# Value products of two attention layers in halves of 64 partitions, without a doubled copy of the input, in a decoder layer on eight cores

### What does this kernel compute?

```python
def attention(xq, xk, Wq, Wk, Wv, Wo):            # 16 heads, Dh = 8, S = 64, D = 128
    q, k, v = heads(xq @ Wq), heads(xk @ Wk), heads(xk @ Wv)
    p = softmax(einsum('bhqd,bhkd->bhqk', q, k) / sqrt(8))
    return merge(einsum('bhqk,bhkd->bhqd', p, v)) @ Wo
x = layernorm(x + attention(x, x, ...))            # "A" in the kernel
x = layernorm(x + attention(x, ctx, ...))          # "B", with biases
x = layernorm(x + experts(x))                      # 2 of 8 experts, relu, capacity 10
```

### What was edited?

`dup` and its two kinds of copies go. Each value product of a sequence becomes two: the input's 64 keys are the weights, and 64 of the 128 columns of the value matrix (those of the heads of half `j`) are streamed, to partitions 64j to 64j+63. The result has 64 columns per sequence instead of 128, and ScalarE reads all of them. Six of the seven products of constants at the start go. The step lists of all four engines are changed as well.

```diff
-        dup = [sb(f"dup{n}", [P, NB, 2, SEQ]) for n in (A, B)]
...
-        V_ps = [bank(1, 3), bank(0, 3)]
+        V_ps = [bank(1, 3)[:, 0:TOK], bank(0, 3)[:, 0:TOK]]
...
-            def twice_self(p):
-
-                pool.wait_ge(keys_done_in if p == 0 else queries_done_in, 16)
-                V.tensor_copy(dup[A][:, 2 * p:2 * p + 2], x[p].rearrange("p (b k) -> p b k", b=2).unsqueeze(2).broadcast_to([P, 2, 2, SEQ])).then_inc(dup_self, 1)
-
-            def twice_cross():
-                pool.wait_ge(cross_done_in, 16)
-                V.tensor_copy(dup[B][:], context.rearrange("p (b k) -> p b k", b=NB).unsqueeze(2).broadcast_to([P, NB, 2, SEQ])).then_inc(dup_cross, 1)
...
@@ GpSimd @@
-            twice_self(0)
-            twice_self(1)
             clear_query_bias()
+            clear_sums()
+            clear_maxima()
             clear_self_values()
-            clear_maxima()
             selectors()
-            clear_sums()
+            constants()
+            mask_key_bias()
+            centring()
+            clip(0)
             clear_cross_values()
-            mask_key_bias()
-            constants()
-            clip(0)
-            twice_cross()
-            centring()
+            clear_experts()
+            cast_before()
             clip(1)
             add_output_bias(0)
-            clear_experts()
-            cast_before()
             add_output_bias(1)
...
@@ ScalarE @@
-                    src = V_ps[n][r].rearrange("p (s j i v) -> p s j i v", j=2, i=2, v=DH)[:, :, j]
+                    src = V_ps[n][r].rearrange("p (s i v) -> p s i v", i=2, v=DH)
...
             one_over_sigma(A, 0)
+            values(B)
             log_sums(A, 1)
             invert(A, 1)
-            values(B)
-            router()
             squares(A, 1)
-            head_router()
             log_variance(A, 1)
             one_over_sigma(A, 1)
+            router()
             turned_max(B, 0)
+            head_router()
...
@@ TensorE @@
+            def half_values(n, b, keys):
+
+                for j in range(2):
+                    last = mm(V_ps[n][SEQ * j:SEQ * j + SEQ, SEQ * b:SEQ * b + SEQ].rearrange("k (g w) -> k g w", g=GROUPS), keys,
+                              wv[n].rearrange("p (g j w) -> p g j w", g=GROUPS, j=2)[:, :, j], start=True, stop=True, skip_group_check=True)
+                return last
...
-                pe.wait_ge(dup_self, 2)
+                pe.wait_ge(keys_done_in, 16)
+                pe.wait_ge(queries_done_in, 16)
                 for b in range(NB):
-                    last = mm(V_ps[A][:, D * b:D * b + D], dup[A][:, b].rearrange("p t k -> p (t k)"), wv[A], start=True, stop=True)
+                    last = half_values(A, b, x[b // 2][:, SEQ * (b % 2):SEQ * (b % 2) + SEQ])
...
-                pe.wait_ge(dup_cross, 1)
                 pe.wait_ge(ont_ready, 1)
                 for b in range(NB):
-                    last = mm(V_ps[B][:, D * b:D * b + D], dup[B][:, b].rearrange("p t k -> p (t k)"), wv[B], start=True, stop=True)
+                    last = half_values(B, b, context[:, SEQ * b:SEQ * b + SEQ])
...
             pe.wait_ge(busy_ready, 1)
-            keep_clock(bank(1, 2), 2)
-            keep_clock(bank(1, 1), 1)
-            keep_clock(bank(0, 0), 1)
             keep_clock(bank(0, 2), 1)
-            keep_clock(bank(1, 1), 2)
             keys_self(0)
             queries_self(0)
+            queries_self(1)
+            scores(A, 0)
             keys_self(1)
-            scores(A, 0)
             values_self()
             turn_max(A, 0)
-            queries_self(1)
             less_max(A, 0)
             scores(A, 1)
             keys_cross()
...
             project_out(A, 0)
+            spread_squares(0)
             values_cross()
-            spread_squares(0)
+            query_bias(0)
             sum_probs(A, 1)
             weigh_values(A, 1)
-            query_bias(0)
             queries_cross(0)
             residual(A, 1)
             project_out(A, 1)
+            spread_squares(1)
+            scores(B, 0)
             router()
-            scores(B, 0)
-            head_router()
-            spread_squares(1)
             query_bias(1)
             turn_max(B, 0)
+            head_router()
             queries_cross(1)
...
@@ VectorE @@
+            sums_of_heads()
+            output_moments(A)
             queries_self(0)
-            output_moments(A)
             row_max(A, 0)
             output_mean(A)
             queries_self(1)
-            sums_of_heads()
             clip(0)
...
```

More of the change, by code:

```diff
@@ L187, in decoder_kernel @@
         b1_in, bq_in, bq_clear, out_done = sem("b1_in"), sem("bq_in"), sem("bq_clear"), sem("out_done")
-        dup_self, dup_cross = sem("dup_self"), sem("dup_cross")
         busy_ready, ones_filled, max_clear, values_clear, experts_clear, ones_set, before_cast, centre_ready, wst_ready, wmv_ready, wo_ready = (
@@ L477, in _ @@
             log_sums(B, 0)
+            turned_max(B, 1)
             invert(B, 0)
-            turned_max(B, 1)
             exponentials(B, 1, 0)
@@ L486, in _ @@
             invert(B, 1)
+            router_exponentials(0)
             dispatched(0)
-            router_exponentials(0)
             squares(B, 1)
@@ L491, in _ @@
             one_over_sigma(B, 1)
+            turned_gates(0)
+            dispatched(1)
             turned_hidden(0, 0)
+            turned_hidden(0, 1)
             router_exponentials(1)
[L494 to L497, removed]
             turned_hidden(1, 0)
             turned_hidden(1, 1)
+            turned_gates(1)
             log_variance(LAST, 0)
@@ L802, in _ @@
             turn_max(B, 1)
+            residual(B, 0)
             route_residual(0)
-            residual(B, 0)
+            less_max(B, 1)
             route(0)
-            less_max(B, 1)
-            queue_places(0)
             project_out(B, 0)
             sum_probs(B, 1)
+            queue_places(0)
             weigh_values(B, 1)
@@ L812, in _ @@
             dispatch(0)
+            project_out(B, 1)
             route_residual(1)
             residual(LAST, 0)
-            project_out(B, 1)
             route(1)
@@ L818, in _ @@
             up(0, 1)
+            queue_places(1)
+            residual(LAST, 1)
+            turn_gates(0)
             turn_hidden(0, 0)
-            residual(LAST, 1)
-            queue_places(1)
-            turn_gates(0)
+            dispatch(1)
             turn_hidden(0, 1)
-            dispatch(1)
+            up(1, 0)
             down(0, 0)
-            up(1, 0)
             up(1, 1)
+            down(0, 1)
+            turn_hidden(1, 0)
+            turn_hidden(1, 1)
+            combine(0, 0)
             turn_gates(1)
[L829 to L832, removed]
             down(1, 0)
@@ L960, in _ @@
             queries_self(1)
-            sums_of_heads()
             clip(0)
             row_max(A, 1)
-            output_moments(B)
             centre_output(A)
             normalise(A, 0)
+            output_moments(B)
             clip(1)
@@ L970, in _ @@
             queries_cross(0)
+            scale_rows(A, 1)
+            row_max(B, 0)
             output_mean(B)
-            row_max(B, 0)
-            scale_rows(A, 1)
+            centre_output(B)
             queries_cross(1)
@@ L978, in _ @@
             find_best(0)
-            centre_output(B)
             choices(0)
-            slots(0)
             scale_rows(B, 0)
             negate_best(0)
+            slots(0)
             normalise(B, 1)
             sort_logits(1)
+            find_best(1)
             invert_sum(0)
-            find_best(1)
+            gates(0)
+            negate_best(1)
+            scale_rows(B, 1)
             choices(1)
-            gates(0)
             keep_hidden(0, 0)
-            scale_rows(B, 1)
+            slots(1)
             keep_hidden(0, 1)
-            slots(1)
-            negate_best(1)
+            keep_hidden(1, 0)
+            keep_result(0, 0)
+            keep_hidden(1, 1)
             invert_sum(1)
             gates(1)
-            keep_result(0, 0)
-            keep_hidden(1, 0)
-            keep_hidden(1, 1)
             keep_result(0, 1)
```

### What does the profiler show before the change?

The page is one execution under the profiler, slowest core; times in us unless marked ns, Lnnn a source line. Parts: engine busy times, 40 slices in busy tenths (PEclk is TensorE's granted clock), DMA queues, the critical chain, the costliest instruction groups (busy, mean ns, idle before and its releaser), DMA issues.

```text
span 45.7 us, 1596 instructions; the slowest of 8 cores (45.0 to 45.7 us)
## 1 busy us (share of the span) xinstructions
PE 39.3 (86%) x663; PEld 30.8 (67%) x663; DVE 19.1 (42%) x57; ACT 21.1 (46%) x64; POOL 10.2 (22%) x25
## 2 busy tenths in 40 slices
PE   0999899789999999995998997999999999998000
PEld 0237598578978989982886885972688268986000
DVE  1000405641952215357309352627944580227810
ACT  0910640088397849416284259583089028200600
POOL 1009998005910506901400000003003000000000
PEclk9999999999999999999999999999999999999995
DMA  0499688656647967288539984630000000000021
GB/s 0 59 302 123 238 187 131 186 204 140 273 90 212 258 158 287 47 316 298 240 93 301 169 308 111 280 158 11 7 14 0 0 0 0 14 0 0 0 74 40
DMA packets 2457, 6.09 MB, mean 133 GB/s; under 512 B 273, under 2 KB 1042, under 8 KB 2450
## 3 DMA queue, kind: packets, MB, share of 16 engines
q1 hardware_dynamic: 2162, 5.79, 44.5%
q10 hardware_dynamic: 288, 0.20, 1.4%
HBM read 5.86 MB, written 0.13 MB: 131 GB/s over the span
## 4 chain that ended last, share of the span: by engine, by line
PE 75%; DVE 12%; ACT 5%; issue 2%; DVEq 0%
PE psum L591 9%; PE psum L750 8%; DVE MX L879 8%; PE psum L733 8%; PE psum L515 7%; PE psum L611 6%; PE psum L739 4%; PE psum L654 4%; PE psum L625 3%; PE psum L666 3%; PE psum L621 3%; ACT PT L388 2%; PE psum L549 2%; PE psum L677 2%; PE psum L580 2%
## 5 line engine op out<-in xcount | busy, mean ns | idle before, releaser
L879 DVE TENSOR_REDUCE MX<-psum 128x16 f32<-128x1024 f32 x4 | 4.9, 1220 | 4.3 <-PE psum L591 4.3
L591 PE MATMUL psum<-Qm,Km 32*128 32x128 f32 x64 | 5.4, 279 | 0.3
L388 ACT ACTIVATE PT<-psum 128x512 f32<-128x512 f32 x8 | 4.3, 594 | 2.3 <-PE psum L625 2.3
L591 PEld LDWEIGHTS psum<-Qm,Km 32*128 32x128 f32 x64 | 4.4, 196 | 0.8 <-ACT MXT L382 0.7
L625 PE MATMUL psum<-MXT,sel 32*128 32x128 f32 x64 | 4.6, 289 | 0.0
L515 PE MATMUL psum<-busy 128*128 128x512 bf16 x7 | 3.2, 628 | 1.0 <-DVE busy L842 1.0
L750 PE MATMUL psum<-w,HT 128*32 128x128 f32 x128 | 3.9, 274 | 0.0
L625 PEld LDWEIGHTS psum<-MXT,sel 32*128 32x128 f32 x64 | 3.8, 185 | 0.0
L733 PE MATMUL psum<-w,buf 128*32 128x512 f32 x32 | 3.8, 595 | 0.0
L611 PE MATMUL psum<-Km,Qm 32*128 32x128 f32 x64 | 3.6, 332 | 0.2 <-DVE Qm L853 0.2
L319 POOL TENSOR_TENSOR gdisp<-disp,gate 128x160 f32<-128x160 f32 x2 | 0.9, 455 | 12.2 <-DVE gate L943 12.2
(11 more groups left out here) (122 smaller groups left out, 75.5 us busy)
## 6 DMA issues: line engine op xcount, KB each, us to landing
w<-in_w SPq DMA_DIRECT2D x8, 512.0 KB, 5.2
b_rows<-in_b SPq DMA_DIRECT2D x1, 512.0 KB, 5.2
cross_in<-in_cross SPq DMA_DIRECT2D x1, 385.5 KB, 4.4
expert_in<-in_experts SPq DMA_DIRECT2D x1, 274.0 KB, 3.4
keys_in<-in_keys SPq DMA_DIRECT2D x1, 132.0 KB, 2.7
queries_in<-in_queries ACTq DMA_DIRECT2D x1, 128.0 KB, 3.1
values_in<-in_values SPq DMA_DIRECT2D x1, 128.0 KB, 2.9
wo_self<-in_wo SPq DMA_DIRECT2D x1, 64.0 KB, 3.1
```

The source lines that it names most:

```text
L388: S_.activation(PT[n][:, p, g:g + 2], banks[:, GROUPS * p + g:GROUPS * p + g + 2, HALF:], ACT.Exp, scale=SCALE).then_inc(e_ready, 1)
L591: return mm(bank(p, g)[:, HALF + P * b:HALF + P * b + P], heads_k(n, p, r, b), heads_q(n, p, r, b), start=False, stop=True, skip_group_che ...
L879: V.tensor_reduce(MX[:, p, :, 0:4], banks[:, GROUPS * p:GROUPS * p + GROUPS, 0:HALF].rearrange("p g (s k) -> p g s k", k=SEQ), AX.X, ALU.m ...
```

### How fast was the old version?

| | before |
|---|---|
| median of 3 runs | 48.24 us (47.61 to 48.74) |
| the profiled execution's own time | 47.48 us |
| its span in the trace, slowest core | 45.7 us (cores 45.0 to 45.7) |
| TensorE matmul busy | 39.3 us, 86% |
| TensorE weight load busy | 30.8 us, 67% |
| ScalarE busy | 21.1 us, 46% |
| VectorE busy | 19.1 us, 42% |
| GpSimd busy | 10.2 us, 22% |
| chain that ended last | TensorE 75%, VectorE 12%, ScalarE 5% |

### What happened to the run time?

New time over old: 1.139, so slower.

The changed kernel took 54.3 us (53.94 to 55.86) against 47.92 us (47.52 to 48.74) for the kernel before in the runs that were compared: ratio 1.139, 95% interval 1.125 to 1.153, or 6.4 us more by the medians and some 6.6 us by the ratio.

A forecast was written before the change was run, and what follows sets the result against it. The prediction took TensorE to bound the kernel where the change acts, with 75% of the chain that ended last. Its terms, -0.3 - 0.3 + 0.3, summed to about -0.3 us, or 47.9 us, range 46.9 to 49.1.

The forecast's parts named there:

- three terms of 0.3 us: Earlier first key product, 0.3 us gained; narrower cross value products, 0.3 us gained; later fast clock, 0.3 us lost.
- The clock: Opening, with a gap before the inputs: TensorE's fast clock comes later on the slowest core, 0.3 us lost.
- The start: First key product up to 0.6 us earlier without six constant products, partly lost to VectorE's order; 0.3 us gained.
- The cross value products: 0.89 us on the chain; in halves, able to use different array columns, about 0.45 us expected.
- The spreading of the squares: Now ahead of the cross values, it waits for ScalarE's squares; part of 0.45 us lost, 0.3 us gain left.
- the other reordering: Step order elsewhere in the kernel: put at zero.
- The way to slower: Fast clock only after the first subtraction, 1.3 us more; squares' waits eat the values' gain; about 49.3 us.

### Why was the prediction wrong?

The prediction summed three terms of 0.3 us to 47.9 us, no clear change; the kernel took 54.3. The change made it 6.6 us slower because TensorE stayed at 1.2 GHz up to some 16 to 19 us on seven of eight cores, which costs 3.9 us on the slowest, and because moves in the lists put waits on the chain: 1.46 us on the slowest core for the load of the output weights, and 1.63 us, the gain of the value products already taken off, where TensorE now waits twice for ScalarE's squares. These three are the 7.0 us by which the slowest core's span grew; the rest of the chain is equal to 0.01 us.

- **The clock: right sign, a size off by more than ten times.** The step said that the fast clock would come somewhat later after a gap and cost 0.3 us; it measured 3.9. It counted busy microseconds, whatever products filled them. In the kernel before with only the value products halved and six of the seven products of constants taken out, TensorE has no idle gap above 0.3 us from 3.9 to 17 us on core 3, and the clock still rose only at about 17 us; seven of eight cores were slow at 10 us, and the time was 51.17 us, 1.078 times the kernel before. The same kernel with the wide value products had the fast clock behind them, at 9.8 us on seven cores, and took 1.040; on the slowest core of its traced execution the clock came at 12.3 us. With seven products of constants and narrow value products it took 1.000. So the narrow products cost nothing while the constants are there, and taking out the constants alone costs about half: on most cores either the constants or the wide value products raised the clock, and the change took both away. The Trainium skill, "TensorE: Matmul & The Clock Gate", What's actually happening, says that the throttled clock is the default and that activity releases it; one score product at 0.42 us first and at 0.27 us later agrees. The same section of the Trainium skill has the warm-up as a matter of time and not of the number of products. Here nearly unbroken products ran at the low pace for some 13 us on core 3, so time alone did not release the clock; the measurement decides.
- **The start: wrong sign.** The step counted 0.3 us gained, since the keys stood ready at 3.5 us. TensorE did begin its first key product there, but VectorE's moments of the output weights had been moved ahead of the masked queries, and the prediction named that order without looking up when the weights land. They landed at about 6.4 us on the slowest core, and the first scores began 1.46 us later than before; on the core where they landed at 4.9 us, the loss was 0.03 us. With the queries first again the changed kernel took 1.120 times the kernel before, instead of 1.139, though the two intervals just overlap.
- **The cross value products: 0.28 us, not 0.45.** They fell from 0.89 to 0.61 us. The Trainium skill, "TensorEngine Tiling (Array Packing)", Theoretical Speedup, allows up to 2 times for a side of at most 64; this case shows 1.5. And 0.2 us went back at once: the spreading of the squares behind them moved the end by 0.42 us instead of 0.22, as equal products do elsewhere in these traces behind products on another tile of the array. With the halved value products alone the kernel took 1.000 times its time before (0.992 to 1.009).
- **The spreading of the squares: seen, but sized at 0.15 us, and for one pair only.** The prediction saw that pair 0's spreading must wait for ScalarE and put the other reordering at zero. Both pairs' spreadings now stand ahead of work that needn't wait for them. Added alone to the kernel before with halved value products and all seven products of constants, these two moves lengthened the stretch from the turned maximum of pair 1 to the first cross maximum from 6.35 to 7.84 us, 1.5 us. The time rose to 1.069, more than these 1.5 us, because the clock also fell on one core. Moving the spreadings back in the changed kernel did not help (1.096 instead of 1.047 with the products and the queries put back): VectorE's changed list had the first cross maximum wait for them, and the clock fell on seven cores.
- **The way to slower had the right parts, too small.** The prediction's strongest way to slower named the late clock and the waits for the squares of both pairs, at 49.3 us. It was short by the length of the low clock, by the size of the waits and by the weights.

Not settled: what it is about the narrow products that leaves the clock low, since they differ from the wide ones in more than one thing (they also take 1.05 us on the chain instead of 2.00 at the low pace); why one core in eight escapes; and how the parts add up over the cores, since single runs give 3.6 us (the clock, by the time of the kernel with halved value products and one product of constants), 0.9 us (the weights, by two ratios) and 1.5 us (the squares, by the stretch of the chain and not by a time), 6.0 of 6.6 us.

### What carries over to other kernels?

Before products are made narrower or fewer in the opening, see in the trace which of them raise TensorE's clock, by the pace of one repeated product on every core, and leave these in place until it is up. An order that moves a step ahead of another is costed by when its slowest input lands, be it a DMA or another engine's result, and a list is moved or undone together with the lists that were fitted to it. The time of a kernel on all cores is that of its worst core: a clock that falls on one core in eight costs the full price.

### What did the runs show of the hardware?

- The low clock outlasted 10 us of nearly unbroken products, most of them on 32 rows or on 32 or 64 columns of the array (core 3 of the kernel with halved value products and one product of constants). In the traced execution of the changed kernel one core in eight escaped it (47.8 us against 51.1 to 52.7).
- The clock also fell in mid-kernel, to a granted 0.50: on seven of eight cores of the changed kernel with products, queries and spreadings put back (on core 4 behind 2 us with 0.90 us busy), on one core of the kernel before with halved value products and the spreadings moved ahead (behind 2 us with 1.39 us busy), and on one core of the changed kernel with only products and queries put back. It stayed there while TensorE was busy for 2.00 of 2 us, for some 3.4 us on some cores and 6.8 us on others. Less busy cores beside them kept 1.00.
- Two products of 128 rows and 128 columns moved the end by 0.22 us behind products on the same tile of the array, and by 0.42 us behind products on another one, at the fast clock.
- The output weights took longer to land where the expert constants were issued earlier: 3.3 to 4.8 us from the issue in the changed kernel, with the experts issued at about 3.0 us, against 2.9 to 3.8 in the kernel before, with 4.7 to 5.2. In every kernel traced here without GpSimd's copies the experts were issued at about 3.0 us: taking out the copies moved that load forward by nearly 2 us, where the prediction had it release nothing. That the one load slows the other was not tried; the kernel before with one product, which issues the experts late, showed 3.1 to 4.4.
